# Three groups of q from scale-only rows, with the shift added later, in an AdaLN layer with retention on 8 cores

**Profile.** How to read it: one execution, slowest core, us unless ns; L and a number is a source line. 1 busy time by engine, 2 the same in 40 slices (tenths; PEclk the granted TensorE clock), 3 DMA queues, 4 the chain that set the end, 5 groups by cost and what they waited for, 6 DMA issues and landing times.

```text
span 391.5 us, 7615 instructions; the slowest of 8 cores (388.1 to 391.5 us)
## 1 busy us (share of the span) xinstructions
PE 320.4 (82%) x2713; PEld 169.6 (43%) x2754; DVE 241.0 (62%) x510; ACT 160.7 (41%) x240; POOL 43.3 (11%) x72
## 2 busy tenths in 40 slices
PE   0042765899999999999999999999779878999672
PEld 0041323345555545555545545555434444555340
DVE  0152473556657577646583453997689838887595
ACT  1178037006734206734102344334303566676750
POOL 4026000000000000000020001020259300000000
PEclk9999999799999999999999999999999989999776
DMA  7999999999956592000029600990431422599818
GB/s 157 207 192 170 226 220 200 202 199 172 209 151 110 84 141 60 3 2 2 2 49 162 223 2 2 155 253 28 98 116 28 81 55 50 160 265 254 215 54 321
DMA packets 29140, 51.64 MB, mean 132 GB/s; under 512 B 19311, under 2 KB 19567, under 8 KB 26928
## 3 DMA queue, kind: packets, MB, share of 16 engines
q0 software_dynamic: 8080, 29.76, 41.2%
q1 hardware_dynamic: 20448, 19.95, 18.6%
q10 hardware_dynamic: 576, 1.45, 1.3%
HBM read 60.20 MB, written 8.39 MB: 175 GB/s over the span
## 4 chain that ended last, share of the span: by engine, by line
PE 61%; DVE 14%; DMA 11%; issue 6%; ACT 5%; SPq 0%; POOL 0%; DVEq 0%; ACTq 0%; POOLq 0%
PE ps_a L821 27%; PE ps_a L812 13%; DMA ybf<-wm 9%; PE ps_b L840 3%; PE ps_b L953 3%; PE psY L888 2%; PE psY L879 2%; ACT qf L607 2%; DVE lst L263 2%; DMA xa<-x 2%; PE psM L789 2%; DVE lst L264 2%; PE psM L979 1%; PE psKV L967 1%; DVE qf L480 1%
## 5 line engine op out<-in xcount | busy, mean ns | idle before, releaser
L812 PE MATMUL ps_a<-hT,wq_sb 128*128 128x512 bf16 x247 | 59.4, 396 | 5.5 <-DVE hT L288 3.2
L381 DVE TENSOR_TENSOR st<-ps_b,kb_sb 128x512 bf16<-128x512 f32 x64 | 41.2, 685 | 31.3 <-PE ps_b L840 31.3
L821 PE MATMUL ps_a<-wv_sb,hT 128*128 128x512 bf16 x240 | 57.7, 380 | 2.1 <-issue 1.9
L821 PE MATMUL ps_a<-wk_sb,hT 128*128 128x512 bf16 x249 | 57.3, 379 | 1.5 <-DVE kt L370 0.8
L361 DVE SCALAR_TENSOR_TENSOR qf<-ps_a,kf_sb,tabq 128x512 bf16<-128x512 f32 x32 | 24.0, 751 | 28.1 <-PE ps_a L812 28.1
L812 PEld LDWEIGHTS ps_a<-hT,wq_sb 128*128 128x128 bf16 x256 | 25.1, 100 | 36.2 <-issue 10.7
L519 ACT ACTIVATE sd<-mv,epst 128x1 f32<-128x1 f32 x32 | 9.5, 296 | 73.0 <-DVE mv L266 61.2
L566 ACT CAST vt<-ps_a 128x512 bf16<-128x512 f32 x32 | 18.7, 585 | 46.1 <-PE ps_a L821 46.1
L821 PEld LDWEIGHTS ps_a<-wk_sb,hT 128*128 128x128 bf16 x256 | 24.3, 98 | 28.7 <-issue 1.9
L370 DVE TENSOR_TENSOR kt<-ps_a,kf_sb 128x512 bf16<-128x512 f32 x32 | 22.0, 686 | 20.1 <-PE ps_a L821 20.0
L821 PEld LDWEIGHTS ps_a<-wv_sb,hT 128*128 128x128 bf16 x256 | 22.6, 98 | 26.1
(11 more groups left out here) (145 smaller groups left out, 412.0 us busy)
## 6 DMA issues: line engine op xcount, KB each, us to landing
ybf<-wm POOLq DMA_DIRECT2D x10, 1024.0 KB, 21.7
xa<-x SPq DMA_DIRECT2D x14, 512.0 KB, 13.2
xa<-x POOLq DMA_DIRECT2D x8, 512.0 KB, 22.6
out<-xa SPq DMA_DIRECT2D x8, 512.0 KB, 3.6
wq_sb<-wq POOLq DMA_DIRECT2D x8, 256.0 KB, 33.2
wk_sb<-wk POOLq DMA_DIRECT2D x2, 1024.0 KB, 38.4
wv_sb<-wv POOLq DMA_DIRECT2D x2, 1024.0 KB, 52.7
wq_sb<-wo POOLq DMA_DIRECT2D x1, 2048.0 KB, 16.9
```

Source lines behind the costliest of these rows:

```text
L381: done(v.tensor_mul(st[c % 2][:, 1024 * gg + 512 * rnd:1024 * gg + 512 * (rnd + 1)], ps_b[:, 512 * gg:512 * (gg + 1)], mask), ("S", c, rnd))
L812: mm = t.matmul(ps, wq[:, 1024 * h + 128 * dc:1024 * h + 128 * (dc + 1)], hT[c % 3][:, 512 * dc:512 * (dc + 1)], start=(dc == 0), stop=(dc ...
L821: mm = t.matmul(ps, hT[c // 4 % 3][:, 512 * dc + 128 * i:512 * dc + 128 * (i + 1)], w[:, 4096 * h + 512 * dc:4096 * h + 512 * (dc + 1)], s ...
```

**Starting point.**

| | us |
| --- | --- |
| median of 3 runs | 396.87 |
| profiled execution, its own time | 393.04 |
| its span on the slowest core | 391.5 |
| TensorE matmul busy | 320.4 (82%) |
| VectorE busy | 241.0 (62%) |
| ScalarE busy | 160.7 (41%) |
| mean granted TensorE clock, as a share of full speed | 0.964 |

**Task.**

```
mod = (silu(c) @ wmod).reshape(8, 6, 1, 1024)
sa, ca, ga, sb, cb, gb = (mod[:, i] for i in range(6))
ga, gb = (2*(g >= 0) - 1) * maximum(abs(g), 0.25)   for g in ga, gb
h = layernorm(x) * (1 + ca) + sa                    # x: (8, 2048, 1024) f32
q, k, v = h @ W_q.T, h @ W_k.T, h @ W_v.T           # 16 heads of 64
attn = (q . k) * gamma_head ** (t - s) / sqrt(64)   for s <= t, else 0
y = groupnorm per head over (time, 64) of attn @ v
x = x + ga * (y @ W_o.T)
h = layernorm(x) * (1 + cb) + sb
h1 = relu((h @ Win + bin)[..., None] * W1 + b1)     # 64 units, 16 inner
x = x + gb * (((h1 * W2).sum(-1) + b2) @ Wout + bout)
```

**Change tried.**

- q of groups 0, 1 and 2 (24 blocks) is computed first. Its rows hT are only scaled by 1 + ca. ScalarE empties these blocks with the group's factor; VectorE later adds the part of the shift (sa times wq, a product that TensorE makes at n = 22) and multiplies by the table, between n = 23 and 70. VectorE adds sa to hT of these groups ahead of their k blocks. Group 3 is done as before.
- Slices 2 and 3 of wm are loaded behind wq and x 10, and multiplied at n = 19 and 21. Slices 4 to 7 are multiplied at later n.
- wm comes in four transfers a slice, laid out so that a transfer's memory is contiguous; wk and wv come in eight pieces each.
- x 4 to 11 are loaded from the sync queue: x 4 and later only when half of wm 1 has landed, x 8 and later when wq 5 has.
- VectorE applies the LayerNorm for chunks 0 to 11 (ScalarE before); chunks 4 to 11 are normalised at earlier n.

```diff
-MOD_AT = {4: 26, 5: 29, 6: 33, 7: 37, 8: 50, 9: 53}
+MOD_AT = {4: 35, 5: 38, 6: 43, 7: 45, 8: 50, 9: 53}
...
-    seq = [("q", g, h) for g in range(2) for h in range(8)]
+    seq = [("q", g, h) for g in range(3) for h in range(8)]
     for g in range(NG):
         for kind in "kv":
             seq += [(kind, c, h) for c in range(4 * g, 4 * g + 4) for h in range(2)]
-        if g + 2 < NG:
-            seq += [("q", g + 2, h) for h in range(8)]
+        if g == 1:
+            seq += [("q", 3, h) for h in range(8)]
...
-NORM_AT = {3 + i: 4 + i for i in range(4)}
-NORM_AT.update({POS["k", 4 * (g - 2), 0] - 1 + 2 * i: 4 * g + i for g in (2, 3) for i in range(4)})
+NORM_AT = {1: 4, 2: 5, 3: 6, 5: 7}
+NORM_AT.update({9 + i: 8 + i for i in range(4)})
+NORM_AT.update({POS["k", 4, 0] - 1 + 2 * i: 12 + i for i in range(4)})
...
+SHIFT_AT = {31: 1, 37: 2}
+TABLE_AT = {14 + j: j for j in range(8)}
+
+QFIN_AT = {23 + j: (0, j) for j in range(8)}
+QFIN_AT.update({32 + j: (1, j) for j in range(8)})
+QFIN_AT.update({63 + j: (2, j) for j in range(8)})
...
+            def ln_hn(c):
+                settle()
+                if c >= 2:
+                    v.wait_ge(S["t_hT"], c - 1)
+                done(v.tensor_scalar(hn[c % 2][:], xa[c % 4][:], rho[:, c:c + 1],
+                                     nmr[:, c:c + 1], ALU.mult, ALU.add), ("hn", c))
+
+            def shift(g):
+                v.wait_ge(S["t_blk"], 8 * (g + 1))
+                for dc in range(8):
+                    a = hT[g][:, 512 * dc:512 * (dc + 1)]
+                    done(v.tensor_scalar_add(a, a, saT[:, dc:dc + 1]), ("sh", g, dc))
+
+            def q_finish(g, j):
+                v.wait_ge(S["a_q"], 8 * g + j + 1)
+                a = qf[g][:, 512 * j:512 * (j + 1)]
+                done(v.scalar_tensor_tensor(a, a, qbs[:, 4 * j + g:4 * j + g + 1],
+                                            tabq[:, 512 * j:512 * (j + 1)], ALU.add, ALU.mult),
+                     ("qf", g, j))
...
+                if n == 21:
+                    v.wait_ge(S["t_mod"], 4)
+                    done(v.tensor_copy(saT[:], psM[:, 0:8]), "sa")
+                    done(v.tensor_copy(saTb[:], psM[:, 0:8]), "sab")
+                    settle()
+                    shift(0)
+                if n == 22:
+                    v.wait_ge(S["t_qb"], 1)
+                    done(v.tensor_mul(
+                        qbs[:].rearrange("p (j g) -> p j g", g=4),
+                        kf_sb[:, K_GSC:K_GSC + 32].rearrange("p (j g) -> p j g", g=4),
+                        psKV[:, 8:16].unsqueeze(2).to_broadcast((128, 8, 4))), "qbs")
+                    settle()
+                    v.wait_ge(S["a_tab"], 8)
...
+            def q_out(n):
+                kind, g, h = BLOCKS[n]
+                sc.wait_ge(S["t_blk"], n + 1)
+                sc.activation(qf[g][:, 512 * h:512 * (h + 1)],
+                              ps_a[:, 512 * (n % 2):512 * (n % 2 + 1)], AF.Identity, bias=0.0,
+                              scale=kf_sb[:, K_GSC + 4 * h + g:K_GSC + 4 * h + g + 1]
+                              ).then_inc(S["a_q"], 1)
...
-            for k in range(4):
-                wm_load(k)
+                for h in range(4):
+                    g.dma_start(stage(k)[:, 1024 * h:1024 * (h + 1)],
+                                wm_d[k, h, :, :]).then_inc(
+                                    S["s_wm1b" if k == 1 and h >= 2 else f"s_wm{k}"], 16)
+
+            wm_load(0)
+            wm_load(1)
             for j in range(8):
                 g.dma_start(wq[:, 1024 * j:1024 * (j + 1)], wq_d[j, :, :]).then_inc(S[f"s_wq{j}"], 16)
-                for c in {3: (4, 5), 4: (6,), 5: (7,)}.get(j, ()):
-                    g.wait_ge(S["a_hn"], c - 3)
-                    g.dma_start(xa[c - 4][:], x_d[128 * c:128 * (c + 1), :]).then_inc(
-                        S[f"s_xq{c - 4}"], 16)
...
+            g.wait_ge(S["s_xq2"], 32)
+            wm_load(2)
+            wm_load(3)
+            for i in range(8):
+                o = 1024 * i
+                g.dma_start(wk[:, o:o + 1024], wk_d[:, o:o + 1024]).then_inc(S[f"s_wk{i // 4}"], 16)
...
+            s.wait_ge(S["s_wm1"], 32)
+            for c in range(4, 12):
+                s.wait_ge(S["d_seq"], vm[("hn", c - 4)])
+                if c == 8:
+                    s.dma_start(iota_sb, io_d[:, :]).then_inc(S["s_io"], 16)
+                    s.wait_ge(S["s_wq5"], 16)
+                s.dma_start(xa[c % 4][:], x_d[128 * c:128 * (c + 1), :]).then_inc(
+                    S[f"s_xq{c % 4}"], 16)
+            s.wait_ge(S["t_blk"], 26)
+            for c in range(12, NCH):
+                s.wait_ge(S["d_seq"], vm[("hn", c - 4)])
                 x_load(c)
...
             t.wait_ge(S["d_seq"], vm["silb"])
             t.wait_ge(S["s_kb"], 16)
-            mod(0)
             turn(0)
             turn(1)
-            mod(1)
+            mod(0)
             turn(2)
             turn(3)
-            mod(2)
-            mod(3)
+            mod(1)
...
+                if n == 19:
+                    mod(2)
+                if n == 21:
+                    mod(3)
+                if n == 22:
+                    t.wait_ge(S["d_seq"], vm["sab"])
+                    for j in range(8):
+                        for dc in range(8):
+                            mm = t.matmul(psKV[:, 8 + j:9 + j],
+                                          wq[:, 1024 * j + 128 * dc:1024 * j + 128 * (dc + 1)],
+                                          saTb[:, dc:dc + 1], start=(dc == 0), stop=(dc == 7))
+                    mm.then_inc(S["t_qb"], 1)
```

More of the change, by code:

```diff
@@ L67 @@
 MIX_AT = {POS["v", c - c % 4, 0] + 2 * (c % 4) + 2: c for c in range(NCH)}
-NORM_AT = {3 + i: 4 + i for i in range(4)}
-NORM_AT.update({POS["k", 4 * (g - 2), 0] - 1 + 2 * i: 4 * g + i for g in (2, 3) for i in range(4)})
+NORM_AT = {1: 4, 2: 5, 3: 6, 5: 7}
+NORM_AT.update({9 + i: 8 + i for i in range(4)})
+NORM_AT.update({POS["k", 4, 0] - 1 + 2 * i: 12 + i for i in range(4)})
 SCALE_AT = {n + 1: c for n, c in NORM_AT.items()}
-HTURN_AT = {5: (4,), 6: (5,), 7: (6, 7)}
-HTURN_AT.update({POS["k", 4 * (g - 2), 0] + 2 + 2 * i: (4 * g + i,) for g in (2, 3) for i in range(4)})
+HTURN_AT = {4: (4,), 5: (5,), 6: (6, 7)}
+HTURN_AT.update({12: (8,), 13: (9,), 14: (10, 11)})
+HTURN_AT.update({POS["k", 4, 0] + 3 + 2 * i: (12 + i,) for i in range(4)})
 KTURN_AT = {POS["k", c, 1] + 1: c for c in range(NCH)}
-AFFINE_AT = {7: (1, 0, 8)}
-AFFINE_AT.update({POS["k", 4 * (g - 2), 0] + 12 + i: (g, 2 * i, 2 * i + 2)
-                  for g in (2, 3) for i in range(4)})
+AFFINE_AT = {6: (1, 0, 8), 14: (2, 0, 8)}
+AFFINE_AT.update({POS["k", 4, 0] + 12 + i: (3, 2 * i, 2 * i + 2) for i in range(4)})
+SHIFT_AT = {31: 1, 37: 2}
[3 more added lines that the diff above has]
+QFIN_AT.update({63 + j: (2, j) for j in range(8)})
 GN_AT = {POS["v", 4 * g, 0] + 9 + j: (g, j) for g in range(3) for j in range(8)}
@@ L99, in build_nc @@
     wo_d = din("wo", [128, 8192])
-    wm_d = din("wm", [12, 128, 4096])
+    wm_d = din("wm", [12, 4, 128, 1024])
     win_d = din("win", [128, 512])
@@ L137, in build_nc @@
     saT = A("saT", [128, 8], F32)
+    saTb = A("saTb", [128, 8], BF16)
+    qbs = A("qbs", [128, 32], F32)
     cbT = A("cbT", [128, 8], F32)
@@ L202, in ps_t @@
     def ps_t(c):
-        ps = ps_b if c < 8 and c % 4 < 2 else psY
+        ps = ps_b if c < 12 and c % 4 < 2 else psY
         return ps[:].bitcast(BF16)[:, 1024 * (c % 2):1024 * (c % 2 + 1)]
@@ L226, in hid, with on_vector, applied @@
         return qf[(1 + pr // 2) % 3][:, 2048 * (pr % 2):2048 * (pr % 2 + 1)]
+    def on_vector(c):
+        return c < 12
+    def applied(c):
+        return c + 1 - 12
     sem_names = (
         ["s_small", "s_kb", "s_kf", "s_io", "s_win", "s_wout", "s_wo"]
-        + [f"s_wm{k}" for k in range(12)]
+        + [f"s_wm{k}" for k in range(12)] + ["s_wm1b"]
         + [f"s_wq{j}" for j in range(8)]
@@ L241, in build_nc @@
            "t_A", "t_s", "t_g", "t_o", "t_h2",
-           "a_sil", "a_tab", "a_sd", "a_hn", "a_hT", "a_kT", "a_v", "a_y", "a_P", "a_gn", "a_r", "a_g", "a_h2", "p_yn", "t_Y15"]
+           "a_sil", "a_tab", "a_sd", "a_hn", "a_hT", "a_kT", "a_v", "a_y", "a_P", "a_gn", "a_r", "a_g", "a_h2", "a_q", "t_qb", "p_yn", "t_Y15"]
     )
@@ L276, in ln_a @@
             def ln_a(c):
-                if c // 4 == 1:
-                    v.wait_ge(S[f"s_xq{c % 4}"], 16)
+                if 4 <= c < 12:
+                    v.wait_ge(S[f"s_xq{c % 4}"], 16 * (c // 4))
                 else:
-                    v.wait_ge(S[f"s_x{c % 4}"], 16 * max(1, c // 4))
+                    v.wait_ge(S[f"s_x{c % 4}"], 16 if c < 4 else 32)
                 ln_stats(c, xa[c % 4])
+            def ln_hn(c):
[15 more added lines that the diff above has]
+                     ("qf", g, j))
             def affine(g, lo, hi):
@@ L287, in affine @@
                     a = hT[g % 3][:, 512 * dc:512 * (dc + 1)]
```

(95 more changed lines are left out.)

1 line of the change is left out of this document (removed).

**Estimate beforehand.** Transfers were taken to bound TensorE up to the first k block, TensorE itself in group 2's q stretch; gains of 6.5, 18.9 and 1.8 us, together 27, less 3, took 396.9 to 373 us, range 365 to 383.

**Outcome.** The edit saved 3.3% of the run time.

The changed kernel takes 383.43 us (median; the kernel before 396.65 in the same comparison), a ratio of 0.9667 with a 95% interval of 0.9645 to 0.9689. It is 13.2 us faster. The forecast was 373 us, a gain of 24, and the range ended at 365 to 383.

A forecast was written before the change was run, and what follows sets the result against it.

The forecast's parts named there:

- q starts near 30 us: Opening: with two modulation slices deferred behind wq and x, the first q block starts near 30 us instead of 42.88.
- q ends near 75 us and k starts near 79, 6.5 us earlier: Opening: 24 q blocks, 41.5 us of matmuls, end near 75 us; first k block near 79 instead of 85.5.
- The bytes ahead of wk are there by about 76 us: Opening transfers: about 15 MB ahead of wk arrive by about 76 us at the DMA rates, some 200 GB/s.
- Group 2's q gives 18.9 us: Stretch where TensorE is the limit: group 2's q leaves 127.2 to 147.7 us, saving 18.9 without two modulation slices.
- 1.8 us from the transposes, 3 lost to VectorE's late additions: k blocks lose four chunks' transposes, 1.8 us gained; VectorE's 24 q finishes and shifts among scores and k cost 3.
- The tail is untouched: End of the kernel: the change leaves the tail's time as it was, no gain or loss.
- The strongest way to the other side: Opening: gated wm, x, wk idle DMA, VectorE lags; k at 105 us, kernel 399 us; no chance of its own given.

**Why the prediction was wrong: the direction held, the size was 10 us too large.**

**What the gain is.** The measured 13.2 us come from the eight matmul blocks of group 2's q (8 x 1.73 = 13.8 us). They left a stretch where TensorE was hardly ever idle (20.06 of 20.5 us busy) for the opening, where it had waited for transfers. In the mean of the traces the stretch from the first v block to group 1's last v became 12.7 us shorter (82.3 to 69.6), the k blocks ahead of it 1.2, and the opening 1.9 longer. That needs both halves of the change. With group 2's q put back behind group 0's v the kernel took 397.56 us, 1.006 of the kernel before: k then started at 77.5 us instead of 85.0, but TensorE stopped for wk and later for a slice of wm, so that no more than 2.0 us of it were left at the first v block. With group 2's q early, but all four modulation slices loaded and multiplied ahead of the first q block, it took 396.83 us, 1.003 of the kernel before: the stretch behind v kept its gain (69.0 us), but v began 15.0 us later than before. The deferred shift opens the room (q starts at 28.4 us in the mean of the cores, before at 42.0); group 2's q fills it.

**Where the 24 us of the forecast went.** It gave 6.5 us to an earlier first k block, 18.9 to group 2's q, 1.8 to the transposes, and took off 3. Measured by the same terms, in the mean of the traces: -1.9, 13.8, 1.2, and 2.2 lost; with 0.6 from the tail that makes 11.5. The first k block is thus 8.4 us off and group 2's q 5.1; the rest nearly cancels.

**"q starts near 30 us": right.** 28.4 us in the mean, 30.3 on the slowest core.

**"q ends near 75 us and k starts near 79, 6.5 us earlier": the step that failed most.** k started at 86.9 us in the mean, 1.9 us later than before, and 87.9 on the slowest core. The forecast took the three groups as 41.5 us of full-clock matmuls, left 3.5 us for waits for x 8 to 11, and added 4 us for the shift's product, two modulation slices and VectorE's shift. x came as forecast (the last chunk had landed by 47.6 + 7.9 = 55.5 us). But on the slowest core the 57.6 us from q (30.3) to k (87.9) are 41.5 of q blocks, 3.6 for eight transposed chunks at 0.45, which the sum credited where they left and never charged where they went, 3.2 for two modulation slices (0.78 each) and the shift's product (1.6), 7.0 of waits, and about 1.6 at the lower clock. The product and the slices cost what was forecast; the transposes, the clock and half of the waits are what the sum left out. The waits are 2.3 us for pieces of wq and 4.5 for scaled rows; of those, one of 2.6 ended with ScalarE's last two copies to hT, ahead of which it ran a table load (1.28 us) and an exponential. TensorE's first eight matmuls behind that wait took 2.81 us instead of 1.73, and the granted clock of 70 to 80 us was 0.83. That this chain and not the transfers set k is seen in two places. No core of the changed kernel waits for wk ahead of its first k block. And with ScalarE's table moved behind those copies, and the transfers left as they were, k started 1.9 us earlier.

**"The bytes ahead of wk are there by about 76 us": also too early.** The last piece of wk landed by 84.7 us. The forecast took one rate of some 200 GB/s. Once x was in and only wm, wk and wv moved, the changed kernel shows 157, 158 and 164 GB/s in the stretches 60 to 70, 70 to 80 and 80 to 90 us, at a DMA share over 1. With group 2's q out of the opening the first k block started at 77.5 us in the mean, 78.7 on the slowest core, so the first half of wk was there in time for a k at 79. The second half was not: TensorE waited 8.0 us for wk in all, and the second k block started at 85.3. Had TensorE's chain been as short as forecast, the k blocks would have been held up by the transfers.

**"Group 2's q gives 18.9 us": the mechanism right, mis-sized by 5.** The forecast read a window of 20.5 us as group 2's q and two modulation slices. It held more. TensorE's timeline of the kernel before (start us, us, line, what) shows two k blocks of group 1 in it, and chunk 3's share of y and state:

```profile
127.03 1.89 PE L812 MATMUL ps_a<-hT,wq_sb 128*128 128x512 bf16 x8
128.85 0.63 PE L879 MATMUL psY<-qf,pbf 64*64 64x128 bf16 x16
129.41 0.64 PE L888 MATMUL psY<-st,vt 128*64 128x128 bf16 x16
129.88 0.42 PE L866 MATMUL psKV<-vt,kt 128*64 128x64 bf16 x16
...
143.93 3.62 PE L821 MATMUL ps_a<-wk_sb,hT 128*128 128x512 bf16 x16
147.75 1.89 PE L821 MATMUL ps_a<-wk_sb,hT 128*128 128x512 bf16 x8 [0.20 <-DVE rho L270]
```

q ended at 143.9, not 147.7, and y and state only moved. What leaves is 8 x 1.73 = 13.8 us. Measured from the first v block to group 1's last, the gain is 12.7.

**"1.8 us from the transposes, 3 lost to VectorE's late additions": about right in size.** The k blocks became 1.2 us shorter (16.9 to 15.7). Between the first v block and group 1's last 1.1 of the 13.8 us are missing, and 1.1 more on the way to the output projection; that all of these 2.2 us are VectorE's is not shown. The waits of TensorE on VectorE are single and short: 0.7 us for the first masked scores, 1.4 against 0.8 for a k block.

**"The tail is untouched": right.** 104.5 us before in the mean, 103.9 after.

**The strongest way to the other side.** It had idle DMA queues and a VectorE that falls behind delay k to 105 us, and the kernel at 399. Neither came: the DMA share stayed at 0.89 to 1.06 from q to k, and k came 2 us late and not 20, so that the gain of group 2's q was kept. The time landed 0.43 us above the top of the range.

**What stays open.** Behind the chain comes the landing of slice 4 of wm, which TensorE needs among group 0's v blocks. With ScalarE's table moved behind the copies k came 1.9 us earlier, yet the kernel took 384.17 us, not to be told from the changed kernel. With slices 4 to 9 multiplied three or four blocks later the same move gave 4.3 us (389.46 to 385.16), of which 2.3 are seen at the output projection. That the slice's landing ate the first gain fits both, but the later places brought a wait of 2.9 us of their own, and no kernel was run that had neither wait. Nor was VectorE's apply of the LayerNorm, or the earlier x, taken back alone; what they add to the earlier start of q is open. With the transfers uncut q started 5.7 us later, with all four slices first 18.8.

**What to carry to other kernels.**

Before pricing work that leaves a window, list what TensorE runs in it, block by block: a window cut at a convenient time may hold its neighbours' work. Work moved into idle time makes the opening as long as its own chain of blocks, transposes, waits and lower clock; add that chain up in full, and take the later of it and of the transfers, each with the rate of the kinds of transfer that are left. When one limit is taken away, look at what lands next: here wk and a modulation slice stood within a few microseconds behind.

**What the runs showed of the hardware.**

- The rate in the GB/s row differed with what moved. With x and wq together the changed kernel shows 256 GB/s (30 to 40 us), with wm, wk and wv alone 157 to 164, both at a DMA share of 1.05 to 1.09.
- Cutting a slice of wm into four transfers of 256 KB did not slow it. Uncut, and with wm's old layout, the kernel was 2 us slower (385.54 against 383.43 us) and q started at 34.1, not 28.4 us, while the last of wk landed by 83.4 instead of 84.7 us. The Trainium skill ("DMA: Bandwidth & Descriptors", section "Bandwidth") advises batches of 1 MiB and more. The measurement decides here: with x in flight beside them, the smaller transfers served the opening better, though they did not land wk sooner.
- ScalarE's table load is 1.28 us in the trace. TensorE's transposes ended at 64.26 us, and the copy of them to hT began at 66.53, behind the load and one exponential: 2.27 us. The Trainium skill ("ScalarE: Activation LUTs", section "What ACT_TABLE_LOAD costs") states about 1283 ns for the load, and the trace agrees with that. The same section of the Trainium skill adds a drain of about 1380 ns, 2.66 us in all. Here the exponential began 1.30 us after the load had begun (64.60 to 65.90), so this switch cost half of that, and the measurement decides.
- A wait of TensorE can cost more than its own length, and need not. After the wait of 2.6 us ahead of group 2's q the slowest core's granted clock was 0.50 from 71 to 73 us, the lower of its two levels (1.2 GHz against 2.4), and the next 31 matmuls took 8.9 us with one small gap (first two lines below, core 2). The same wait on core 1 left the clock at full, and 32 matmuls took 7.39 us (last line). It went the first way on five of the eight cores. A wait of 4.1 us in another run was followed by eight matmuls in 3.57 us, one of 2.9 us in a third by eight in 1.89, as at full clock.

```profile
69.04 2.81 PE L893 MATMUL ps_a<-hT,wq_sb 128*128 128x512 bf16 x8 [2.62 <-DVE hT L327]
72.07 5.91 PE L893 MATMUL ps_a<-hT,wq_sb 128*128 128x512 bf16 x23 [0.22 <-issue]
...
68.51 7.39 PE L893 MATMUL ps_a<-hT,wq_sb 128*128 128x512 bf16 x32 [2.53 <-DVE hT L327]
```

- VectorE applied the LayerNorm in 0.81 us a chunk; ScalarE had taken 1.24 for the same.
